# A mixture of experts in one kernel: the shared expert by groups of four token tiles, cut into pieces beside the routing

### Which function is being tuned?

```python
x = x + L0_xattn(_layernorm(x), ctx_2048, ctx_2048, ...)
x = x + L0_ffn(_layernorm(x), ...)      # the part that changes
x = x + L1_xattn(_layernorm(x), ctx_2048, ctx_2048, ...)
x = x + L1_ffn(_layernorm(x), ...)

# L0_ffn: E = 64 experts, K = 6 a token, CAP = 128 slots each, I = 192, SI = 384
scores = softmax(xf @ gate_w.T)
topk_w, topk_idx = top_k(scores, K)
# pos = the number of earlier choices of the same expert; a choice with pos >= CAP is dropped
buf_tok = full((E, CAP), T).at[sorted_e, pos].set(sorted_tok, mode='drop')
buf_w = zeros((E, CAP)).at[sorted_e, pos].set(sorted_w, mode='drop')
g, u = split(einsum('ech,ehi->eci', xp[buf_tok], gate_up_proj), 2)
eo = einsum('eci,eih->ech', silu(g) * u, down_proj) * buf_w[..., None]
routed = zeros((T + 1, h)).at[buf_tok.reshape(-1)].add(eo.reshape(-1, h))[:T]
shared = silu(xf @ shared_gate_w.T) * (xf @ shared_up_w.T) @ shared_down_w.T
return routed + shared
```

### Which lines change?

The shared expert takes four tiles at a time. Its up side is six products a group, each 512 columns wide (two for each 128 of the hidden width), with three PSUM banks; its down side is one product a tile. These 40 pieces are laid out in one list, and each of the 16 choices is followed by two of them on every engine; the eight left over run after the last choice. Tiles are normalised and turned four ahead of their choice. The gate's weights are loaded in the attention before, and the first eight experts' weights are issued one after each of the first eight tiles' row stores, behind the clearing of the table, and no more ahead of it. A choice has 12 chained VectorE operations where it had 21. ScalarE loads the table of exponentials after each pair of pieces, by an activation of one column. The loops over tiles are unrolled. The statistics of the last tiles are worked out in small parts between choices.

```diff
+FAR = 1 << 20
+GROUP = 4
+PARTS = SI // 128
...
+    def rest_parts(self, dve, X):
...
+            yield
...
+        yield from self.parts(dve, 1, slice(SETTLED, TILES))
+    def rest_at_once(self, dve, X):
+        for _ in self.rest_parts(dve, X):
+            pass
+        dve.wait_ge(self.mem["moments_chain"], self.done(1))
...
                         sp.wait_ge(vz_set, 2 * (b + 1))
                         load_context(b + 2)
+                    if (b, s) == (1, 0) and "gate_w" in dram:
+                        sp.dma_start(mem["gate_w"][:], dram["gate_w"]).then_inc(mem["gate_in"], 16)
                     if s == 1 and b >= 1:
                         store_values(QUADS * b - 1)
                     if at == 1 and QUADS * b + quad + 1 < QUADS * B:
...
+        gate_w = mem["gate_w"]
+        xT = [sb(f"xT{p}", [128, KT, GROUP * 128], F32) for p in range(2)]
+        silu = [sb(f"silu{p}", [128, GROUP * 128], F32) for p in range(2)]
+        hid = sb("hid", [128, PARTS, GROUP * 128], F32)
+        warm = sb("warm", [128, TILES + 1], F32)
...
+        up = [pb(f"up{n}", [128, N], F32) for n in range(3)]
+        wide = up[0:2]
+        route = pb("route", [128, N], F32)
+        logits, place = route[:, 0:E_N], route[:, E_N:2 * E_N]
...
+        ROUTE_OPS = 12
...
+        REST_AT_ONCE = 3
...
+        PIECES = [("up", 0, n) for n in range(2 * PARTS)]
+        for g in range(1, TILES // GROUP):
+            PIECES += [("down", g - 1, 0), ("down", g - 1, 1), ("up", g, 0), ("down", g - 1, 2),
+                       ("down", g - 1, 3)] + [("up", g, n) for n in range(1, 2 * PARTS)]
+        PIECES += [("down", TILES // GROUP - 1, j) for j in range(GROUP)]
...
+            for n, t, name in ((0, sg_w, "shared_gate"), (1, su_w, "shared_up"), (1, sd_w, "shared_down")):
...
+            for t in range(TILES):
...
+                sp.dma_start(token_rows[128 * t:128 * (t + 1), :], xl[t % AHEAD][:]).then_inc(xl_stored[t % AHEAD], 16)
+                if t < RING:
+                    load_expert(t, t)
...
+            def turn(t):
...
+                if t >= 2:
...
+                    mm = pe.transpose(tp[t % 2][:, k, :], xl[t % AHEAD][:, 128 * k:128 * (k + 1)], ident[:])
...
+            def logits_of(t):
+                g, at = t // GROUP, 128 * (t % GROUP)
...
+                if t > 0:
...
+                    pe.wait_ge(place_read, t)
...
+                    mm = pe.matmul(logits, xT[g % 2][:, k, at:at + 128], gate_w[:, k, :],
+                                   start=(k == 0), stop=(k == KT - 1))
...
+            def places_of(t):
+                p = t % 2
...
+            def shared_up(g, n):
+                m, use = n // 2, 2 * PARTS * g + n
+                if g == 0 and n < 2:
+                    pe.wait_ge(weights_in[n], 16 * (n + 1))
+                if n == 0:
+                    pe.wait_ge(xT_set, GROUP * (g + 1))
+                if use >= len(up):
+                    pe.wait_ge(silu_set if n % 2 else hid_set, (use - len(up)) // 2 + 1)
+                for k in range(KT):
+                    mm = pe.matmul(up[use % len(up)][:], (sg_w, su_w)[n % 2][:, k, 128 * m:128 * (m + 1)],
+                                   xT[g % 2][:, k, :], start=(k == 0), stop=(k == KT - 1))
+                mm.then_inc(up_made, 1)
+            def shared_down(g, j):
+                t = GROUP * g + j
+                pe.wait_ge(hid_set, PARTS * (g + 1))
+                if t >= 2:
+                    pe.wait_ge(added, t - 1)
+                for m in range(PARTS):
+                    mm = pe.matmul(down[t % 2][:], hid[:, m, 128 * j:128 * (j + 1)], sd_w[:, m, :],
+                                   start=(m == 0), stop=(m == PARTS - 1))
+                mm.then_inc(down_made, 1)
+            def piece(i):
+                kind, g, n = PIECES[i]
+                (shared_up if kind == "up" else shared_down)(g, n)
+            for _ in range(8):
+                pe.matmul(up[0][:, 0:128], ident[:], ident[:], start=True, stop=True)
+            for t in range(AHEAD):
+                turn(t)
+                if t == 0:
+                    pe.wait_ge(mem["gate_in"], 16)
+                    logits_of(0)
...
+            for t in range(TILES):
+                if t > 0:
+                    logits_of(t)
+                piece(2 * t)
+                if t + AHEAD < TILES:
+                    turn(t + AHEAD)
+                places_of(t)
+                piece(2 * t + 1)
+            for i in range(2 * TILES, len(PIECES)):
+                piece(i)
...
+            def turned_out(t):
+                g, at = t // GROUP, 128 * (t % GROUP)
...
+                if g >= 2:
+                    act.wait_ge(up_made, 2 * PARTS * (g - 1))
+                nc.scalar.copy(xT[g % 2][:, :, at:at + 128], tp[t % 2][:]).then_inc(xT_set, 1)
+            def piece_out(i):
+                kind, g, n = PIECES[i]
+                if kind == "up" and n % 2 == 0:
+                    use = PARTS * g + n // 2
+                    act.wait_ge(up_made, 2 * use + 1)
+                    if use >= 2:
+                        act.wait_ge(hid_set, use - 1)
+                    nc.scalar.activation(silu[use % 2][:], up[2 * use % len(up)][:], ACT.Silu).then_inc(silu_set, 1)
+            def table_of_exponentials(n):
+                nc.scalar.activation(warm[:, n:n + 1], ident[:, 0:1], ACT.Exp)
+            table_of_exponentials(TILES)
+            for t in range(AHEAD):
+                turned_out(t)
+            for t in range(TILES):
...
+                nc.scalar.activation(ex[:], logits, ACT.Exp, bias=nmax[:], accum_out=total[:]).then_inc(ex_set, 1)
+                piece_out(2 * t)
+                if t + AHEAD < TILES:
+                    turned_out(t + AHEAD)
+                piece_out(2 * t + 1)
+                table_of_exponentials(t)
+            for i in range(2 * TILES, len(PIECES)):
+                piece_out(i)
...
+            def normalise(t):
+                n = t % AHEAD
+                if t >= AHEAD:
...
+                    dve.wait_ge(xl_stored[n], 16 * (t // AHEAD))
+                if t == SETTLED:
+                    dve.wait_ge(mem["moments_chain"], norm.done(1))
...
+            def piece_out(i):
+                kind, g, n = PIECES[i]
+                if kind == "down":
+                    t = GROUP * g + n
+                    dve.wait_ge(down_made, t + 1)
+                    dve.tensor_tensor(X[:, t, :], down[t % 2][:], X[:, t, :], ALU.add).then_inc(added, 1)
+                elif n % 2:
+                    use = PARTS * g + n // 2
+                    dve.wait_ge(silu_set, use + 1)
+                    dve.wait_ge(up_made, 2 * use + 2)
+                    if g > 0:
+                        dve.wait_ge(down_made, GROUP * g)
+                    dve.tensor_tensor(hid[:, n // 2, :], up[(2 * use + 1) % len(up)][:], silu[use % 2][:], ALU.mult)\
+                       .then_inc(hid_set, 1)
+            def choose(t, rest):
+                p = t % 2
...
+                if t > 0:
+                    piece_out(2 * t - 1)
...
+                if t + AHEAD < TILES:
+                    normalise(t + AHEAD)
...
                 chain(dve.memset(best[:, TOP:8], -1.0))
                 own(dve)
                 chain(dve.match_replace(left[:], best[:], pp[:], -2.0))
-                if kt >= 2:
+                if t >= 2:
                     dve.wait_ge(place_made, t - 1)
                 chain(dve.tensor_scalar(chosen[p][:], left[:, 0:E_N], -2.0, None, ALU.is_equal))
                 dve.tensor_tensor(so_far[1 - p][:], so_far[p][:], chosen[p][:], ALU.add).then_inc(chosen_set, 1)
-                chain(dve.tensor_tensor(weight[:], pp[:, 0:E_N], chosen[p][:], ALU.mult))
-                dve.wait_ge(silu_set, t + 1)
-                dve.wait_ge(wide_made, 2 * t + 2)
-                if kt >= 2:
-                    dve.wait_ge(down_made, t - 1)
-                dve.tensor_tensor(hid[p][:], wide[1][:, 0:SI], silu[:], ALU.mult).then_inc(hid_set, 1)
-                if kt > 0:
-                    add_shared(t - 1, 1 - p)
+                chain(dve.scalar_tensor_tensor(first_slot[:], chosen[p][:], float(FAR), slot_or_far[:],
+                                               ALU.mult, ALU.add))
+                for _ in range(REST_AT_ONCE):
+                    next(rest, None)
                 dve.wait_ge(place_made, t + 1)
-                chain(dve.scalar_tensor_tensor(kept[:], place, float(CAP), chosen[p][:], ALU.is_lt, ALU.mult))
                 chain(dve.scalar_tensor_tensor(slot[:], place, float(E_N), first_slot[:], ALU.mult, ALU.add))
                 dve.sem_inc(place_read, 1)
-                chain(dve.tensor_tensor(slot[:], slot[:], kept[:], ALU.mult))
-                chain(dve.tensor_tensor(weight[:], weight[:], kept[:], ALU.mult))
                 own(dve)
                 chain(dve.max(slots8[:], slot[:]))
-                chain(dve.tensor_scalar(dropped[:], slots8[:], 0.0, float(SLOTS + 1), ALU.is_equal, ALU.mult))
```

(132 more changed lines are left out.)

### What did one profiled run look like?

One profiled execution on the slowest core, in us unless ns is written; L12 is line 12 of the kernel. 1 busy time (PEld: TensorE's weight loads), 2 busy tenths in 40 slices (PEclk: granted clock), 3 DMA queues, 4 the chain that ended last, 5 costly groups with the idle time before them and its releaser, 6 DMA issues. The chain is left out here.

```text
span 1752.1 us, 28217 instructions
## 1 busy us (share of the span) xinstructions
PE 1667.3 (95%) x9208; PEld 887.1 (51%) x9208; DVE 1097.0 (63%) x2380; ACT 857.1 (49%) x1650; POOL 745.3 (43%) x669
## 2 busy tenths in 40 slices
PE   9899999999998998799999977899999999998998
PEld 6333333333337886688888853333333333336664
DVE  5987888788875777122222248587888787873221
ACT  1377766776662433122222210477666666663443
POOL 5847565756000776211111137767666733000000
PEclk9899999999999999899999989799999999998999
DMA  7454555455208100599999858888887855204000
GB/s 199 78 95 102 113 113 97 92 112 101 54 22 297 34 25 19 187 341 354 347 351 351 311 167 163 145 142 159 160 161 142 156 107 102 57 20 157 0 0 12
DMA packets 121216, 247.30 MB, mean 141 GB/s; under 512 B 24466, under 2 KB 25874, under 8 KB 120724
## 3 DMA queue, kind: packets, MB, share of 16 engines
q1 hardware_dynamic: 90804, 186.21, 40.5%
q0 software_dynamic: 20480, 42.04, 11.6%
q10 hardware_dynamic: 9824, 17.70, 2.8%
HBM read 153.05 MB, written 40.47 MB: 110 GB/s over the span
## 5 line engine op out<-in xcount | busy, mean ns | idle before, releaser
L835 DVE TENSOR_REDUCE a1mx<-a1sc 128x1 f32<-128x512 f32 x512 | 331.6, 683 | 93.8 <-PE a1sc L587 92.7
L835 DVE TENSOR_REDUCE a0mx<-a0sc 128x1 f32<-128x512 f32 x512 | 328.0, 683 | 80.5 <-PE a0sc L587 80.3
L774 ACT ACTIVATE a0probs<-a0st 128x512 f32<-128x512 f32 x512 | 277.6, 594 | 149.6 <-PE a0st L608 147.3
L774 ACT ACTIVATE a1probs<-a1st 128x512 f32<-128x512 f32 x512 | 277.6, 594 | 149.3 <-PE a1st L608 146.4
L1311 PEld LDWEIGHTS m0wide<-m0gxT,m0w 128*128 128x128 f32 x1536 | 183.6, 194 | 31.8 <-issue 31.8
L1311 PE MATMUL m0wide<-m0gxT,m0w 128*128 128x128 f32 x1536 | 184.1, 277 | 1.7 <-ACT m0gxT L1365 1.7
L1536 POOL DMA_INDIRECT m0gx<-token_rows,m0tokens x64 | 60.9, 952 | 237.2 <-PE m0tp L1290 226.2
L622 PE MATMUL a0o_ps<-a0probs,a0vz 128*32 128x512 f32 x1024 | 138.1, 612 | 0.2 <-ACT a0probs L774 0.2
L608 PE MATMUL a1st<-a1qst,a1kst 49*128 49x512 f32 x512 | 130.8, 504 | 7.6 <-DMA a1qst<-a1mrow 7.6
L622 PE MATMUL a1o_ps<-a1probs,a1vz 128*32 128x512 f32 x1024 | 137.5, 609 | 0.2 <-ACT a1probs L774 0.2
L608 PEld LDWEIGHTS a1st<-a1qst,a1kst 49*128 49x128 f32 x512 | 48.8, 185 | 175.3 <-ACT a1probs L774 129.5
(11 more groups left out here) (274 smaller groups left out, 2703.3 us busy)
## 6 DMA issues: line engine op xcount, KB each, us to landing
m0w<-in_gate_up SPq DMA_DIRECT2D x64, 768.0 KB, 6.2
m0w<-in_down SPq DMA_DIRECT2D x64, 256.0 KB, 6.8
expert_rows<-m0eo ACTq DMA_DIRECT2D x64, 256.0 KB, 7.2
a0kst<-a0halves SPq DMA_DIRECT2D x96, 128.0 KB, 4.2
a1kst<-a1halves SPq DMA_DIRECT2D x96, 128.0 KB
a0qst<-a0halves SPq DMA_DIRECT2D x93, 128.0 KB, 4.5
a1qst<-a1halves SPq DMA_DIRECT2D x93, 128.0 KB, 5.8
m0w<-in_down SPq DMA_DIRECT2D x64, 128.0 KB, 8.3
```

The lines of the kernel that those rows point to most:

```text
L774: nc.scalar.activation(probs[g % PROBS][:, 2 * pair + e, :], st[:, n % BANKS, :], ACT.Exp, scale=scale).then_inc(exp_set, 1)
L835: dve.tensor_reduce(mx[q % 2][:, col:col + 1], sc[:, sc_use[gs, j] % BANKS, :], AX.X, ALU.max, negate=True).then_inc(max_set, 1)
```

### What were the times without the change?

| what | value |
|---|---|
| time, median of 3 runs | 1753.68 us |
| the profiled execution's own time | 1754.07 us |
| its span | 1752.1 us |
| mean granted TensorE clock | 0.973 of full speed |
| TensorE busy, whole span | 1667.3 us (95%) |
| VectorE / ScalarE / GpSimd busy | 1097.0 / 857.1 / 745.3 us |
| first shared-expert matmul of the tile stage starts | 538.45 us |
| first scatter of a choice starts | 570.6 us |
| table read back, issue | 705.17 us |
| ScalarE table loads in the tile stage | 31, of 1.28 us each |

### What happened to the run time?

New time over old: 0.9861, so faster.

| what | before | after |
|---|---|---|
| time, median | 1753.71 us (4 runs) | 1728.16 us (4 runs, 1727.16 to 1730.05) |
| ratio to before, 95% interval | | 0.9861 (0.9843 to 0.9878) |
| span of the profiled execution | 1752.1 us | 1727.1 us |

The account below looks back on a forecast made before the run. TensorE was taken to pace the tile and expert stages; the vanished wait of 17.35 us plus 2.5 us of slow clock, about 20 us, gave 1733.5 us, range 1727 to 1743, with the rest only moving earlier.

Parts of the forecast that it names:

- the wait would vanish: Between TensorE's last shared product and the first gathered tokens: the wait of 17.35 us goes.
- The low clock behind the wait: Start of the expert stage: most of the stretch with the clock granted at 0.50 for 6 us goes, 2.5 us.
- The early start of the scatters: GpSimd's 96 scatters begin near 548 us instead of 570.6, need some 125 us; tokens ready at about 684 us, before TensorE.
- the shared work ends near 693 us again: Tile stage: 151 us of work plus 5 us of waits, less 1 us at the start, against 155 us before.
- The 0.43 us an instruction: Steady-state time of a down instruction, used to size a 512-wide up piece at about 3.4 us, all 40 pieces 124 us.
- The allowance of 5 us: Tile stage: 5 us allowed for TensorE's waits on VectorE and between groups.
- logits, turns and places: TensorE's other work in the tile stage: about 1.7 us a tile, 27 us.
- 1 us on the start: Start of the tile stage: a gain of 1 us.
- The way to slower: Tile stage: VectorE needing 10.5 us a choice, 168 us of choices, ending near 730 us, time 1771 us; slower given 0.03.

### Why was the prediction right, and where it was off?

**The main cause.** The gain of 25.5 us (1753.7 to 1728.2; 24.4 us by the ratio) is for the most part one wait that went: TensorE stood idle for 17.35 us between the shared expert and the first gathered tokens, and now for 0.85 us. The last choice is ready at 659.8 us instead of 695.7, and 25 us of shared work (eight pieces, 660.5 to 685.8 us) run behind it, beside the last scatters, the read-back and the first gather. With the same pieces spread so that none was left behind the last choice, the shared work ended at nearly the same time (687.05 against 685.8 us), TensorE waited 16.0 us, and the kernel took 1744.0 us: 15.9 us of the gain were gone. That the wait would vanish was predicted, and it did.

**The low clock behind the wait, forecast at 2.5 us: right.** Before, the clock was granted at 0.50 for 6 us as the experts began; the first expert's up products took 5.08 us and the first turn 1.10 us. After, they took 2.92 and 0.72 us, together 2.5 us less, and the expert stage shrank from 316.9 to 314.4 us. The Trainium skill, TensorE: Matmul & The Clock Gate, section What's actually happening, says that the gate sets the engine's clock to 1.2 or 2.4 GHz by how busy it has been; by that rule the trace agrees here, where idling was followed by half the rate.

**The early start of the scatters: right, and it carries the gain.** Predicted: from 548 us, for some 125 us, tokens ready near 684 us. Measured: first scatter at 547.9 us, last one done at 676.2 us, first gather issued at 679.4 us. In the kernel before, the tokens were used 3.5 us after the first gather was issued (707.2 to 710.75 us); by that, an estimate, they were ready here at about 683 us, some 3 us before TensorE. The 0.85 us that TensorE still waits end with VectorE's last addition of the shared expert (685.86 to 686.55 us), for which the kernel waits there. GpSimd is now a chain of 128.3 us: 95.9 us for the 96 scatters, 27.3 us between them, some 5 us for clearing weight buffers among them, and after its first choice it waits for VectorE only 0.3 us more. With the table cleared as late as before, it ran from 572.8 to 700.7 us, TensorE waited 21.4 us and the time was 1751.6 us: nearly everything lost. The same early clearing in the kernel before gained nothing (ratio 1.0004), since there the last choice came last.

What made the scatters late in the kernel before is for the larger part the issue: SyncE issued the clearing at 555.0 us, behind 24 DMAs of experts' weights, and at 531.9 us in the changed kernel. The first scatter came 15.6 us after that issue; in the changed kernel with late clearing it came 5.7 us after the issue (567.1 us). The Trainium skill, DMA: Bandwidth & Descriptors, section Queues, rings and completion order, says that on each DMA engine descriptors are consumed in ring order. The 15.6 us behind the 24 DMAs fit that rule, but no run takes this part apart from the late issue.

**The failed term: "the shared work ends near 693 us again".** It ended at 685.8 us, 7 us earlier, and this is why the time came out 5.3 us under the point of 1733.5: the stage gave 6.2 us where the sum had nothing, and the wait 16.5 us where it had 17.35. The pieces themselves were sized well: 3.43 us for a 512-wide up piece, start to start, and 123.6 us for all 40. (The 0.43 us an instruction that the prediction used is this pace and not 2.84 / 6, which is 0.47.) Two terms were mis-sized. The allowance of 5 us for waits on VectorE and between groups was too large: TensorE's waits in the stage come to about 2.3 us for VectorE (1.5 for the counts, 0.8 for the hidden product). And logits, turns and places, put at 1.7 us a tile, 27 us, came to 22.8 us, what is left of the 148.7 us when the 40 pieces (123.6 us) and those waits are taken off. Of this difference 2.7 us are no saving: four turns and the first logits come ahead of the first shared product here, and so outside the 148.7 us. The rest was too high from the start, as the kernel before shows about 1.4 us a tile (0.44 for a turn, 553.70 to 554.14 us, and 0.98 for place and logits, 556.71 to 557.69 us).

Part of what the stage gained on before, 6.2 us, is that its first products no longer ran slowly: the first 24 took 5.11 us at a clock of 0.64, against 2.9 us in steady state. The prediction put 1 us on the start. The other 4 us are left to the 512-wide up products, to the three further turns that now lie ahead of them (about 1.3 us) and to the order of the pieces; the up side alone went from about 2 x 2.68 us a tile to 3.43 x 6 / 4 = 5.15 us, 3.4 us over 16 tiles. No run isolates the grouping.

**The way to slower: VectorE as the pace.** The prediction priced it at 10.5 us a choice and 1771 us. A choice takes 7.53 us. It is a near thing all the same: with the 21 operations put back a choice takes 8.63 us, TensorE waits 11.4 us for the counts and 4.6 us for the hidden product, and the kernel takes 1744.8 us. The 12 operations were no part of the prediction's sum, yet without them about 16 us would be missing. The two passes over 384 elements with broadcast operands took 549 and 558 ns; the kernel before has a product over 384 elements without broadcast, and it took 557 ns, so no cost of the broadcast shows. The Trainium skill, VectorE: DVE Perf Modes, section The TRN2 errata, gives (N+151)/0.96 ns for an fp32 tensor-tensor add. At 384 elements that is an estimate of 557 ns, and the trace agrees.

**What stays open.** Of the difference between the two spans, 1.4 us lie before the mixture and -1.6 us behind it. Over the eight profiled executions (the two kernels and six variants) the mixture began at 529.7 to 531.7 us and the part behind it took 722 to 728 us, whatever the variant, so both are within the scatter of single executions. The grouping by four tiles, the normalising four tiles ahead, the statistics in small parts, the early load of ScalarE's table and the unrolled loops were never taken away alone; what each gives isn't known. Early clearing, work left behind the last choice and the short choice each cost 16 to 23.5 us when taken away alone. They are conditions of one gain, and don't add up.

### What carries over to other kernels?

Where a stage ends in a long hand-over (here six scatters, a read-back and a gather, 15 us from the last choice to the first usable tokens), find the work that the hand-over does not need and put it behind the last thing that it does need; then check every chain that feeds the hand-over, since one late start (the clearing of a table behind 8 experts' weights) takes back nearly all. When work is cut into pieces that several engines take in a fixed order, look at where in that order a consumer takes the last piece of a group: one place too late cost 3.4 us a time.

### What did the runs show of the hardware that was not expected?

The clock at the start of the stage did not need the eight products of the identity with which TensorE begins it in the changed kernel: it was 0.64 from 538 to 545 us in the kernel before, where TensorE had waited 3.7 us for the shared gate's weights before its first logits, and 1.00 in the same stretch of both the changed kernel and the one without those products, where turns and logits came earlier. That the wait is the reason is argued and not shown, since no run takes it away alone. And the clock did not go by TensorE's waits alone. Where the experts begin, the kernel without those products has the same waits as the changed kernel (0.8 us each), but its clock fell for a few microseconds:

```profile
PE m0tp L1310 <- issue: 0.8, 1, 0.8
core 0: us, PE busy (x) PEld busy (x) DVE busy (x) ACT busy (x) POOL busy (x), PEclk, DMA share, GB/s
690.00:694.00 4.00, 4.00 (x23) 4.00 (x23) 0.00 (x0) 0.00 (x0) 0.72 (x1) 0.57 0.21 66
```

while the changed kernel kept it:

```profile
688.00:692.00 4.00, 3.39 (x28) 3.23 (x28) 0.24 (x1) 0.86 (x3) 0.95 (x1) 1.00 0.25 70
```

There the 24 up instructions of the first expert took 4.55 us without the products and 2.92 us with them. Four microseconds at 0.57 cost about 1.7 us (an estimate, 4 x 0.43), in one execution of each kernel; whether the products have a part in it isn't shown.
